# One node per 64-row half of a slot: the count windows of a graph aggregation built on two row tiles

### Which function is being tuned?

```python
def _gcn(x, W, b, src, dst, norm):
    h = x @ W
    msg = h[src] * norm[:, None]
    out = jax.ops.segment_sum(msg, dst, num_segments=N)
    return out + b
...
h = jnp.maximum(_layernorm(x, axis=-1), 0.0)
x = x + _L0_gnn_ref(h, edge_index, W1, b1, W2, b2)      # two _gcn
h = jnp.maximum(_layernorm(x, axis=-1), 0.0)
x = x + _L1_gnn_ref(h, edge_index, edge_attr, u, batch0, w1, b1, w2, b2, w3, b3)
```

### Which lines change?

A slot of 128 rows no longer holds the edges of a pair of nodes, one behind the other. Rows 0-63 hold up to 64 edges of a node of the first half of the block, rows 64-127 those of a node of the second half, fetched by a gather of their own. Each half is multiplied by itself: 64 rows of `st` with 49 columns of `mv`, into the window of its own PSUM bank; 16 matmuls fill two windows, where 8 did. A node's 49 counts lie side by side in PSUM, and ScalarE reads them with a stride of 49. The operand `mv` is 50 wide instead of 98. The number of rounds follows from the largest number of edges of one node over 64, where it was that of a pair over 128. The first edges of the nodes are loaded in rows and transposed by TensorE, in place of a load of every other element, and the counting of rounds changes with them.

```diff
-PN = 2
-MV = PN * HI
-WP = 4
-WN = WP * PN
+SLOTS = P // 2
+MV = HI + 1
+WN = 8
...
-UP = UW * WP
+UP = UW * WN // 2
...
-FETCHES = 2 * NB
+FETCHES = 4 * NB
...
-ROUNDS = -(-E // P) + 1
+ROUNDS = -(-E // SLOTS) + 1
+AROUNDS = -(-E // ASLOTS) + 1
...
-                with nc.allow_non_contiguous_dma(reason="every other node's first edge, once"):
-                    sp.dma_start(pstart[:, :], first_d[0:NP].rearrange("(b p t) -> p b t", p=TP, t=PN)[:, :, 0]
-                                 ).then_inc(s_next, 16)
+                sp.dma_start(startT[:, :], first_d[0:NP].rearrange("(k p) -> k p", p=TP)).then_inc(s_next, 16)
...
-                ch.link(nc.vector.tensor_tensor(pairT[:, :], nextT[:, PN - 1:P:PN], firstT[:, 0:P:PN], ALU.subtract))
-                nc.vector.tensor_reduce(mxT[:, :], pairT[:, :], AX.X, ALU.max).then_inc(s_mxT, 1)
                 ch.link(nc.vector.tensor_tensor(nextT[:, :], nextT[:, :], firstT[:, :], ALU.subtract))
+                nc.vector.tensor_reduce(mxT[:, :], nextT[:, :], AX.X, ALU.max).then_inc(s_mxT, 1)
+                dve.wait_ge(s_mxT, 1)
...
-                for k in range(2):
-                    ch.link(nc.vector.tensor_scalar(cap[:, k, :], cap[:, k, :], mx[:, k:k + 1], None, ALU.is_lt,
-                                                    ALU.add, accum_out=rnd[:, k:k + 1]))
-                ch.link(nc.vector.tensor_copy(rounds_i[:, :], rnd[:, :]))
+                ch.step(nc.vector.tensor_scalar(cap[:, :], cap[:, :], mx[:, 1:2], None, ALU.is_lt,
+                                                ALU.add, accum_out=rnd[:, :]))
+                ch.link(nc.vector.tensor_scalar(mx[:, 0:1], mx[:, 0:1], float(SLOTS - 1), None, ALU.add))
+                ch.link(nc.vector.tensor_copy(most_i[:, :], mx[:, 0:1]))
+                ch.step(nc.vector.tensor_scalar(rounds_i[:, 0:1], most_i[:, :], SLOTS.bit_length() - 1, None,
+                                                ALU.logical_shift_right))
+                ch.link(nc.vector.tensor_copy(rounds_i[:, 1:2], rnd[:, :]))
+                dve.wait_ge(s_start_p, 1)
+                ch.link(nc.vector.tensor_copy(pstart[:, :], start_p[:, :]))
...
+                pe.wait_ge(s_next, 48)
+                nc.tensor.transpose(start_p[:, :], startT[:, :], ident[0:FETCHES, 0:FETCHES]).then_inc(s_start_p, 1)
...
                         for k in range(2):
-                            nc.gpsimd.indirect_dma_start(
-                                out=ql[:, h, k, :, :].rearrange("p s t -> p (s t)"), out_offset=None, in_=ql_d,
-                                in_offset=bass.IndirectOffsetOnAxis(
-                                    ap=start_i[:, h, k:k + 1], axis=0)).then_inc(fetched[h], 16)
+                            for s in range(2):
+                                nc.gpsimd.indirect_dma_start(
+                                    out=ql[:, h, k, s * SLOTS:(s + 1) * SLOTS, :].rearrange("p s t -> p (s t)"),
+                                    out_offset=None, in_=ql_d,
+                                    in_offset=bass.IndirectOffsetOnAxis(
+                                        ap=start_i[:, h, 2 * s + k:2 * s + k + 1], axis=0)).then_inc(fetched[h], 16)
...
+                                first = k % 2 * BP + k // 2 * WN
                                 nc.scalar.copy(
-                                    adj[:, bass.ds(b % 2, 1), :, bass.ds(j * GN + k * WN, WN)]
+                                    adj[:, bass.ds(b % 2, 1), :, bass.ds(j * (GN // 2) + first, WN)]
                                     .rearrange("p b h d -> p (b h) d"),
-                                    win_p[:, k % 4, 0:WP * MV].rearrange("p (h d) -> p h d", d=WN)
+                                    win_p[:, k % 4, 0:WN * HI].rearrange("p (d h) -> p h d", h=HI)
                                 ).then_inc(evicted, 1)
...
-                    def build_window(r, i, odd, k):
-
-                        n = r * NW + i * GW + (k + 1)
+                    def build_windows(r, i, odd, k):
+
+                        n = r * NW + i * GW + (k + 2)
                         if k % UW == 0:
-                            pe.wait_ge(hot_ready, (r * NG + i) * GU + (k // UW + 1 + 2 * BG * GU))
-                        pe.wait_ge(evicted, n)
-                        for c in range(WP):
-                            pair = k % UW * WP + c
-                            ins = nc.tensor.matmul(win_p[:, k % 4, 0:WP * MV]
-                                                   .rearrange("p (h c t) -> p h c t", c=WP, t=PN)[:, :, c, :],
-                                                   st[:, odd, k // UW, pair, :], mv[:, odd, k // UW, pair, :],
-                                                   start=True, stop=True)
-                        ins.then_inc(built, 1)
+                            gate(pe, hot_ready, (r * NG + i) * GU + (k // UW + 1 + 2 * BG * GU))
+                        gate(pe, evicted, n)
+                        for c in range(WN):
+                            pair = k % UW // 2 * WN + c
+                            for s in range(2):
+                                part = slice(s * SLOTS, (s + 1) * SLOTS)
+                                ins = nc.tensor.matmul(win_p[:, k % 4 + s, c * HI:(c + 1) * HI],
+                                                       st[part, odd, k // UW, pair, :],
+                                                       mv[part, odd, k // UW, pair, 0:HI],
+                                                       start=True, stop=True)
+                                if c == WN - 1:
+                                    ins.then_inc(built, 1)
...
                             for j in range(BG):
-                                for k in range(GW):
-                                    build_window(r, b * BG + j, (1 - half + j) % 2, k)
-                                    if j == 0 and k == GW - HG:
+                                for k in range(0, GW, 2):
+                                    build_windows(r, b * BG + j, (1 - half + j) % 2, k)
+                                    if j == 0 and k == 0:
                                         open_block(r, b - 1)
-                                    if k >= GW - HG:
-                                        multiply(half, j, k - (GW - HG))
+                                    for m in range(k, k + 2):
+                                        if m >= GW - HG:
+                                            multiply(half, j, m - (GW - HG))
```

More of the change, by code:

```diff
@@ L47 @@
 HG = HI // BG
-BP = BN // PN
+BP = BN // 2
 TP = BP // 2
-FETCHES = 2 * NB
+FETCHES = 4 * NB
 AC = 19
@@ L189, in build @@
             groupT = sb("groupT", [HI, P // GN], F32, ph)
-            pairT = sb("pairT", [HI, P // PN], F32, ph)
+            startT = sb("startT", [FETCHES, TP], F32, ph)
             mxT = sb("mxT", [HI, 1], F32, ph)
             endc = sb("endc", [1, P], F32, ph)
-            cap = sb("cap", [1, 2, ROUNDS], F32, ph)
+            cap = sb("cap", [1, AROUNDS], F32, ph)
+            most_i = sb("most_i", [1, 1], I32, ph)
             len_g = sb("len_g", [1, NG], F32, ph)
             mx = sb("mx", [1, 2], F32, ph)
-            rnd = sb("rnd", [1, 2], F32, ph)
+            rnd = sb("rnd", [1, 1], F32, ph)
             stats = sb("stats1", [P, HI, 6], F32, ph)
@@ L204, in build @@
             mx_p = ps("mx_p", [1, HI], ph)
+            start_p = ps("start_p", [TP, FETCHES], ph)
             tp = ps("tp1", [P, TB * P], ph)
@@ L229, in build @@
             s_mx_p = sem("s_mx_p", ph)
+            s_start_p = sem("s_start_p", ph)
             s_disT = sem("s_disT", ph)
@@ L289, in _ @@
                                allow_small_or_imprecise_dtypes=True).then_inc(s_iota, 1)
-                nc.gpsimd.iota(iota_mv[:, :], [[1, HI], [HI, PN]], base=0, channel_multiplier=0,
+                nc.gpsimd.iota(iota_mv[:, :], [[1, MV]], base=0, channel_multiplier=0,
                                allow_small_or_imprecise_dtypes=True).then_inc(s_iota, 1)
@@ L297, in _ @@
                 nc.gpsimd.memset(qlpad[:, 1:PADC * 2:2], 0.0).then_inc(s_pads, 1)
-                nc.gpsimd.iota(cap[:, 0, :], [[P, ROUNDS]], base=0, channel_multiplier=0,
+                nc.gpsimd.iota(cap[:, :], [[ASLOTS, AROUNDS]], base=0, channel_multiplier=0,
                                allow_small_or_imprecise_dtypes=True).then_inc(s_iota, 1)
-                nc.gpsimd.iota(cap[:, 1, :], [[ASLOTS, ROUNDS]], base=0, channel_multiplier=0,
-                               allow_small_or_imprecise_dtypes=True).then_inc(s_iota, 1)
-                nc.gpsimd.iota(pcode[:, :], [[MV * TP, FETCHES]], base=0, channel_multiplier=MV,
+                nc.gpsimd.iota(pcode[:, :], [[HI * TP, FETCHES]], base=0, channel_multiplier=HI,
                                allow_small_or_imprecise_dtypes=True).then_inc(s_iota, 1)
@@ L421, in _ @@
             def _(pe):
-                pe.wait_ge(s_iota, 9)
+                pe.wait_ge(s_iota, 8)
                 pe.wait_ge(s_heads_f, 1)
@@ L643, in aggregate @@
```

(25 more changed lines are left out.)

### What does the profiler show before the change?

One profiled execution on the slowest core, in us unless ns is written; L12 is line 12 of the kernel. 1 busy time (PEld: TensorE's weight loads), 2 busy tenths in 40 slices (PEclk: granted clock), 3 DMA queues, 4 the chain that ended last, 5 costly groups with the idle time before them and its releaser, 6 DMA issues. The chain is left out here.

```text
span 1466.4 us, 31863 instructions
## 1 busy us (share of the span) xinstructions
PE 1129.7 (77%) x10323; PEld 748.2 (51%) x10323; DVE 889.9 (61%) x1544; ACT 483.8 (33%) x1067; POOL 236.3 (16%) x171
## 2 busy tenths in 40 slices
PE   0001209999990779999999999638999999999975
PEld 0001109999990556666666666313444444444443
DVE  1727669888873979999999995540223222222221
ACT  0003310000000868888888886230111111111111
POOL 1470070000003482222323000210000000000000
PEclk9999999999995789999999999778999999999985
DMA  6331237898962264644665446879477777777600
GB/s 143 101 105 52 56 120 236 281 286 279 287 189 63 90 216 134 208 160 160 219 222 198 153 159 230 278 251 287 147 230 222 231 232 233 226 238 229 161 14 11
DMA packets 231950, 268.97 MB, mean 183 GB/s; under 512 B 30937, under 2 KB 202499, under 8 KB 231721
## 3 DMA queue, kind: packets, MB, share of 16 engines
q1 hardware_dynamic: 137318, 173.71, 38.9%
q10 hardware_dynamic: 89904, 81.89, 16.8%
q0 software_dynamic: 4688, 12.84, 2.7%
HBM read 176.39 MB, written 92.02 MB: 183 GB/s over the span
## 5 line engine op out<-in xcount | busy, mean ns | idle before, releaser
L787 ACT CAST adj_all<-win_p 128x392 f32 x784 | 346.8, 498 | 43.8 <-PE win_p L837 21.8
L837 PEld LDWEIGHTS win_p<-mv,st 128*128 128x128 f16 x3136 | 212.4, 100 | 141.5 <-ACT adj_all L787 26.2
L837 PE MATMUL win_p<-mv,st 128*128 128x98 f16 x3136 | 255.2, 211 | 18.2 <-ACT adj_all L787 15.1
L735 DVE TENSOR_TENSOR st<-iota_lo,code 128x2048 f16 x196 | 243.5, 1243 | 29.0 <-PE win_p L837 15.8
L1377 PE MATMUL dense_p_b<-adj_all,g_hi 128*128 128x512 f16 (+1 forms) x637 | 232.8, 373 | 19.2 <-SPq L1135 16.2
L551 PE MATMUL agg_p<-ahot,arows 128*64 128x64 f32 x3724 | 219.8, 223 | 34.5 <-DVE ahot L592 34.5
L852 PE MATMUL dense_p<-adj_all,g_hi 128*128 128x448 f16 x686 | 241.1, 352 | 1.3 <-DVE total L746 0.8
L852 PE MATMUL dense_p<-adj_all,g_lo 128*128 128x448 f16 x686 | 241.7, 352 | 0.0
L551 PEld LDWEIGHTS agg_p<-ahot,arows 128*64 128x64 f32 x3724 | 219.7, 139 | 34.5 <-DVE ahot L592 34.5
L1377 PE MATMUL dense_p_b<-adj_all,g_lo 128*128 128x512 f16 (+1 forms) x637 | 232.6, 372 | 0.0
L735 DVE TENSOR_TENSOR mv<-iota_mv,code 128x1568 f16 x196 | 191.3, 976 | 0.0
(11 more groups left out here) (164 smaller groups left out, 977.0 us busy)
## 6 DMA issues: line engine op xcount, KB each, us to landing
adj_d<-adj_all ACTq DMA_DIRECT2D x14, 5488.0 KB, 19.4
adj_all<-adj_d SPq DMA_DIRECT2D x11, 6272.0 KB, 23.7
arows<-in_edge_attr_dram SPq DMA_DIRECT2D x98, 608.0 KB, 3.6
adj_all<-adj_d SPq DMA_DIRECT2D x7, 896.0 KB, 9.9
disb<-dis_d SPq DMA_DIRECT2D x24, 256.0 KB, 5.1
hT_d<-hT ACTq DMA_DIRECT2D x12, 256.0 KB, 2.0
cur<-hT_d SPq DMA_DIRECT2D x12, 256.0 KB, 7.5
h1T_d<-total SPq DMA_DIRECT2D x12, 256.0 KB, 6.6
```

The costliest lines, as they stand in the source:

```text
L735: ins = nc.vector.tensor_tensor(hot[:, bass.ds((b * BG + j) % 2, 1), u, :, :] .rearrange("p a w (n t) -> p (a w) n t", t=2), iota[:, :].re ...
L787: nc.scalar.copy(adj[:, bass.ds(b % 2, 1), :, bass.ds(j * GN + k * WN, WN)] .rearrange("p b h d -> p (b h) d"), win_p[:, k % 4, 0:WP * MV] ...
L837: ins = nc.tensor.matmul(win_p[:, k % 4, 0:WP * MV] .rearrange("p (h c t) -> p h c t", c=WP, t=PN)[:, :, c, :], st[:, odd, k // UW, pair, ...
```

### What were the times without the change?

| | us |
|---|---|
| median of 3 runs | 1468.79 (1465.5 to 1470.16) |
| profiled execution, its own time | 1468.15 |
| profiled execution, span | 1466.4 |
| TensorE busy, whole span | 1129.7 (77%) |
| VectorE busy | 889.9 (61%) |
| ScalarE busy | 483.8 (33%) |
| GpSimd busy | 236.3 (16%) |

### What did the forecast say?

TensorE was taken as full in the aggregation, VectorE nearly as long. Terms 36 + 6 + 5 + 3 - 4 = 46 us less gave 1423 us; with 7 us for array changes, 1430 us, range 1400 to 1492.

### Did it help?

Run time went up by 7.4%.

The changed kernel takes 1576.64 us (median of 9 runs, 1571.59 to 1583.41) against 1468.45 us before: 1.0737 times, 95% interval 1.0716 to 1.0757, or 108 us slower. The profiled execution spans 1572.5 us.

What follows compares the result with a forecast made beforehand.

Steps and rivals of the forecast that it cites:

- first step: Aggregation windows on TensorE: eight 49-column matmuls replace four of 98, the same 392 columns, so only overlapping halves save time.
- A window's matmuls drop from 0.19 to 0.14 us: Aggregation, TensorE: partly overlapping row halves save 0.05 us in each of 56 windows over 13 blocks, 36 us.
- changing between half and full array: Aggregation, each window pair on TensorE: switching array size may cost something, taken as 7 us.
- VectorE's mv operation: Aggregation, 14 times per block: 976 ns shrinks by about 0.43 us with 50/98 of the elements, keeping VectorE out of the way.
- 6 us were to come in the first block: First aggregation block, without dense work: the shorter VectorE mv operation gives 6 us.
- The start gives back 8 us: Stage start: the strided load's 9.9 us wait gives back about 5 us, the two counts nearly all of 3.8, summed as 3.
- the doubled gathers cost 4: Before the first block: four instead of two gathers per fetch cost about 4 us.
- The strongest other way: Aggregation windows: halves run serially, eight matmuls take 0.216 us, 1478 us in all; no own chance given, slower overall 0.27.

Runs made afterwards that it cites:

- A body of 2905 instructions: The kernel before, with TensorE's loop body over the blocks written out for four blocks instead of two, same matmuls and order: 1471.51 us, ratio 1.0018.
- a body of 1875 instructions: The changed kernel without the g_lo dense product, each window's last two nodes in one 98-column matmul: 1498.97 us, ratio 1.0179.

### Why was the prediction wrong?

The forecast was 1430 us (1400 to 1492); the kernel takes 1576.6, 108 us more than before.

**The main cause is the supply of TensorE's instructions, which the prediction did not price.** Its first step put eight matmuls where four had stood and counted the columns alone, which stayed the same; the instructions that this adds stood at nothing, without a reason. That step failed. The change turns four matmuls per window into eight, each with a weight load, so the loop over two blocks grows from 1455 to 2295 instructions. At 1455 it is not fetched again (24 packets on the instruction queue in the whole program, 0.39 MB); at 2295 it is (86 packets, 1.41 MB; 43 of them between 570 and 880 us, where the kernel before has none), and TensorE wants 38 instructions per us, where it wanted 24. It stands still for 11.7 us in each two blocks, mostly inside windows with nothing in the program to wait for, each time with an instruction packet that lands 1.3 to 2.0 us before the matmuls go on, and the granted clock falls from 1.00 to 0.50 behind the longest gaps. With the same row tiles, the same columns and the same hand-over, but one matmul of 98 columns for two of 49, the gaps were gone, the queue was back at 24 packets and the kernel took 1493.9 us: the added instructions cost 82.7 of the 108 us. With the added instructions on the full array, without row tiles, gaps of 2.9 and 3.9 us stood at each turn of the loop too.

What makes the supply slow was partly settled. A body of 2905 instructions used up at the old 24 per us stood still for 2.3 and 2.5 us at its two jumps back and cost 1.8 us in all, within the noise; its packets came late beside the store as well (13.6 to 15.4 us apart, 7 to 11 otherwise), and no gap followed. With only a seventh of each 5.5 MB store the changed kernel took 1531.0 us, 45.6 less, while the kernel before gained 3.4 from the same: the fetches wait beside the store, where 11.2 and 9.0 us passed from packet to packet, and 8.6 and 6.8 with the small one. With the blocks written out without a jump back it took 1555.1, 21.5 less. These shares overlap and are not a sum. By the Trainium skill's "Runtime: NRT & Kernel Launch", Instruction fetch mechanics, a kernel need not fit, since the sequencer streams the next page while it runs the present one, and a taken branch to a page that isn't there forces a fetch; the branch part agrees with the 3 us at each turn, but that the cost is mostly hidden holds here only for the slow consumer. That rate rather than size decides between the 2905-instruction body and this one is inferred from those runs. They also differ in the number of jumps back, two against five, and perhaps in where the body begins within a packet: behind the jump the second gap came 0.9 us after the restart here, 1.9 us after it with the full-array matmuls of 49 columns, and not at all with the body of 2905. That was not varied, and a fast stream that is never fetched anew wasn't achieved: a body of 1875 instructions was still fetched (73 packets), with gaps of 3.3 and 2.6 us.

Point by point:

- *A window's matmuls drop from 0.19 to 0.14 us, 36 us gained, less 7 us for changing between half and full array.* The overlap was real: 26 ns for two halves of 49 columns, against 47 ns for one matmul of 98. The size of the change of tile was what failed. The eight pairs of halves take about 0.2 us for two windows, but 0.31 us pass until the dense matmul starts and 0.28 us, not 0.19, until the next short one. A window pair takes 1.17 us, not 1.02. The gain of 36 us less 7 became a loss of 1.4 us per block, about 18 us in 13 blocks.
- *The hand-over of two windows at a time was given no price.* TensorE now needs two free windows at once. With the added instructions taken out it waited 4.9 us for evictions in two blocks, against 2.0 before. With the longer pairs this accounts for 4.4 of the 4.5 us that two blocks still took more, and so for most of the 24 us (1493.9 against 1469.7 us) that remained without the instruction gaps.
- *VectorE's mv operation was to shrink by 0.43 us and stay out of the way.* It shrank from 976 to 578 ns, 0.40 us; half the elements alone would have made it 0.48, so the forecast held back a fixed part without saying so. Over the aggregation this bought nothing, because TensorE was the bound.
- *6 us were to come in the first block, which has no dense work.* They didn't come: the distance from the second to the third fetch grew from 26.2 us to 29.5, with a granted clock of 0.50 in 480 to 500 us against 0.71 before. Without the added instructions it was still 28.6 us, so the fetches are not what took them.
- *The start gives back 8 us and the doubled gathers cost 4.* The head is 2.8 us shorter: the counting went from 3.8 to 0.3 us, but the wait for the loads only from 9.9 to 8.6. The first transposes of the stage begin at 469.87 us against 467.51, so the gathers cost 5.1 us, near the forecast.
- *The strongest other way was serial halves, 27 ns for each matmul, 1478 us.* This was the wrong rival. The halves are not serial, and where full-array matmuls of 49 columns were run they took 41 ns each, not 27. The supply of instructions was not among the rivals.

### What carries over to other kernels?

Splitting matmuls costs instructions, two each, so count the instructions of the loop body and how many per us the engine must get, and look at the instruction queue's packets beside the gaps that wait on "issue" in the middle of a group. When those packets rise with the change, a big store in the same stretch is a competitor. And small tiles between full-array matmuls pay at each change, here about 0.2 us per change there and back, so they want long runs of their own kind.

### What did the runs show of the hardware?

- Two 64-row matmuls of 49 columns take 26 ns together. One full-array matmul of 49 columns with its weight load takes 41 ns up to the next start, hardly less than the 47 ns of one with 98 columns: on the full array nothing is gained by fewer columns at this size.
- A loop body of 1455 instructions on TensorE was not fetched again, one of 1875 was. Fetched again it cost 2.3 to 2.5 us a jump back at 24 instructions per us, 6.8 us at about 30 (2351 in two blocks, which without gaps and at the full clock take 77 us by an estimate, 14 groups of 8 windows at 5.5 us), and 7.9 us at 38, where gaps of 1.5 and 2.4 us in mid-block were added.
- A packet of 16 KB on the instruction queue took 0.9 to 1.0 us beside the four gaps, and the matmuls went on 1.3 to 2.0 us after it. Beside a store of 5.5 MB they came 11.2 and 9.0 us apart, with a seventh of it 8.6 and 6.8, and about 6.5 with none.
- A 5.5 MB store per block cost one kernel 0.2% and the other, whose loop body is fetched anew, 3%: 3.4 and 45.6 us less with a seventh of it.
